# Two wide attentions: q and k parts cleared by DMA, and the value weights split later on GpSimd

### What does this kernel compute?

```python
mod = (_silu(L0_c) @ L0_wmod).reshape(L0_c.shape[0], 6, 1, -1)   # gives shift, scale and gate
h = _layernorm(x, axis=-1) * (1 + ca) + sa
x = x + ga * _L0_attn_ref(h, L0_attn_Wq, L0_attn_Wk, L0_attn_Wv, L0_attn_Wo, L0_attn_bo)
...
def _L0_attn_ref(x, Wq, Wk, Wv, Wo, bo):          # H, DH = 16, 64
    q = (x @ Wq).reshape(b, s, H, DH)
    k = (x @ Wk).reshape(b, s, H, DH)
    v = (x @ Wv).reshape(b, s, H, DH)
    scores = jnp.einsum('bqhd,bkhd->bhqk', q, k) * SCALE
    attn = jax.nn.softmax(scores, axis=-1)
    out = jnp.einsum('bhqk,bkhd->bqhd', attn, v).reshape(b, s, H * DH)
    return out @ Wo + bo
```

### Which lines change?

The two clears of `k_b` and `q_b` by GpSimd's memset are gone. SyncE issues two DMAs instead, behind those of the first weights and of the value weights, that copy the block of zeros `core.zeros` (128 x 512, in SBUF), repeated 4 and 5 times, into `k_b` and `q_b`. The users of the cleared tiles wait for these DMAs by a signal of their own. GpSimd also waits, before it splits the value weights, until VectorE has normalised its share of the last batch.

```diff
--- before.py
+++ after.py
@@ -347,7 +347,8 @@
          "ctx_made", "y_full", "y_gated", "x_added", "w_high", "w_split", "b_cleared",
          "wv_loaded", "wv_high", "wv_split", "h_high", "h_split", "v_psum", "v_by_act", "v_by_dve"))
     wslot = [signal(core, f"weights_slot{n}") for n in range(WS)]
-    CLEARS = 8
+    CLEARS = 6
+    parts_cleared = signal(core, "parts_cleared")
     V_JOBS = [(Q * b + q, c) for b in range(B) for c in range(2) for q in range(Q)]
     V_BANKS, V_FIRST = 3, 8
     Z_STEPS = Q if causal else Q - 1
@@ -410,6 +411,9 @@
 
                 load(0)
                 sp.dma_start(wv_s.rearrange("p c n -> p (c n)"), wv).then_inc(wv_loaded.sem, 16)
+                for parts in (q_b, k_b):
+                    sp.dma_start(parts[:].bitcast(F32), core.zeros[:].unsqueeze(1).broadcast_to(list(parts.shape)))\
+                      .then_inc(parts_cleared.sem, 16)
                 for g in range(1, WS):
                     load(g)
                 sp.dma_start(wo_sb[:], wo.rearrange("g f n -> f g n")).then_inc(loaded.sem, 16)
@@ -475,21 +479,22 @@
                     pool.tensor_tensor(wv_lo[:, c, :], wv_s[:, c, :], wv_hi[:, c, :].bitcast(F32), ALU.subtract)\
                         .then_inc(wv_split.sem, 1)
 
-                pool.memset(k_b[:].bitcast(F32), 0.0).then_inc(cleared.sem, 1)
                 split(0)
-                pool.memset(q_b[:].bitcast(F32), 0.0).then_inc(cleared.sem, 1)
+                pool.wait_ge(*ln.xn_dve(B))
                 pool.wait_ge(*wv_loaded(16))
                 split_values(0)
                 split_values(1)
                 split(1)
                 pool.wait_ge(*w_split(2))
+                pool.wait_ge(*parts_cleared(32))
                 for h in range(2):
-                    pool.wait_ge(*cleared(2 + h))
+                    if h:
+                        pool.wait_ge(*cleared(h))
                     pool.memset(k_b[max_rows(h), h::2, :].bitcast(F32), 1.0).then_inc(cleared.sem, 1)
-                pool.wait_ge(*cleared(4))
+                pool.wait_ge(*cleared(2))
                 pool.tensor_tensor(ident_r[:], core.ident[:], core.zeros[:, 0:P], ALU.add).then_inc(cleared.sem, 1)
                 pool.memset(to_rows[:], 0.0).then_inc(cleared.sem, 1)
-                pool.wait_ge(*cleared(6))
+                pool.wait_ge(*cleared(4))
                 for h in range(2):
                     pool.memset(to_rows[:, h, h * 16:h * 16 + 16], 1.0).then_inc(cleared.sem, 1)
                 pool.wait_ge(*loaded(32))
@@ -717,7 +722,7 @@
                     if b:
                         ln.modulate(act, b - 1)
                         high_of_h(b - 1)
-                act.wait_ge(*cleared(2))
+                act.wait_ge(*parts_cleared(32))
                 for h in range(2):
                     high_of_q(h)
                 ln.modulate(act, B - 1)
@@ -821,7 +826,7 @@
                         low_of_h(b - 2)
                 ln.normalise_first(dve, B - 1)
                 low_of_h(B - 2)
-                dve.wait_ge(*cleared(2))
+                dve.wait_ge(*parts_cleared(32))
                 for h in range(2):
                     low_of_q(h)
                 low_of_h(B - 1)
@@ -837,7 +842,7 @@
                q_high=NJ, k_high=NJ, q_made=NJ, k_made=NJ, s_full=NJ * Q, neg_max=NJ * Q, max_turned=NJ, max_placed=NJ,
                probs_full=NJ * Q, probs=NJ * Q, masked=NJ if causal else 0, z_step=NJ * (Z_STEPS - 1), z_summed=NJ, z_full=NG,
                z_inverse=NG, z_spread=128 * NG, o_full=NG, ctx_made=NG, y_full=NG, y_gated=B, x_added=B, w_high=NG, w_split=NG,
-               b_cleared=CLEARS, wv_loaded=16, wv_high=2, wv_split=2, h_high=B, h_split=B, v_psum=len(V_JOBS),
+               b_cleared=CLEARS, parts_cleared=32, wv_loaded=16, wv_high=2, wv_split=2, h_high=B, h_split=B, v_psum=len(V_JOBS),
                v_by_act=len(V_JOBS) // 2, v_by_dve=len(V_JOBS) // 2, **ln.ends)
```

### Where does the old version spend its time?

The page is one execution under the profiler, slowest core; times in us unless marked ns, Lnnn a source line. Parts: engine busy times, 40 slices in busy tenths (PEclk is TensorE's granted clock), DMA queues, the critical chain, the costliest instruction groups (busy, mean ns, idle before and its releaser), DMA issues. The chain is left out here.

```text
span 2205.1 us, 31698 instructions
## 1 busy us (share of the span) xinstructions
PE 1862.3 (84%) x10028; PEld 1224.4 (56%) x10028; DVE 1537.5 (70%) x2917; ACT 1205.3 (55%) x2148; POOL 987.8 (45%) x1672
## 2 busy tenths in 40 slices
PE   5999999996899889996799975599689999996470
PEld 4655555554788544443677753478566565554360
DVE  4777777775677766663688764599967777775752
ACT  3666666663788745553455552355566666662330
POOL 4466666663333223333333000133447777774435
PEclk8999999998899879995899987699899999998585
DMA  4033333222221100000311000134203333333252
GB/s 156 8 30 29 30 29 29 28 26 35 87 68 58 36 1 1 1 1 26 128 39 39 1 1 3 64 128 154 75 8 32 34 32 35 31 33 47 121 153 63
DMA packets 105882, 104.87 MB, mean 48 GB/s; under 512 B 20593, under 2 KB 88132, under 8 KB 105094
## 3 DMA queue, kind: packets, MB, share of 16 engines
q1 hardware_dynamic: 102406, 94.69, 21.6%
q0 software_dynamic: 3328, 8.33, 1.2%
HBM read 74.44 MB, written 11.80 MB: 39 GB/s over the span
## 5 line engine op out<-in xcount | busy, mean ns | idle before, releaser
L695 ACT ACTIVATE probs_t<-p_ps 128x512 f32<-128x512 f32 (+3 forms) x512 | 258.3, 517 | 214.1 <-PE p_ps L571 197.8
L761 DVE TENSOR_REDUCE neg_max<-s_ps 128x1 fp32r<-128x512 f32 (+3 forms) x512 | 296.3, 579 | 70.6 <-PE s_ps L554 43.9
L585 PE MATMUL o_ps<-probs_t,v 128*64 128x512 f32 (+3 forms) x1024 | 234.3, 537 | 2.3 <-POOL probs_t L447 2.2
L567 PE MATMUL p_ps<-q_parts,k_parts_a 128*128 128x512 f32 (+3 forms) x512 | 216.2, 422 | 0.0
L91 PE MATMUL up_ps<-h_high_e,w_high_e 128*128 128x512 f32 x488 | 200.8, 411 | 12.5 <-DVE product_e L2086 6.3
L1444 POOL TENSOR_TENSOR w_high_e<-w_slot_e,zeros 128x256 fp32r<-128x256 f32 (+1 forms) x110 | 84.5, 787 | 276.7 <-PE up_ps L93 174.4
L92 PE MATMUL up_ps<-h_low_e,w_high_e 128*128 128x512 f32 x488 | 196.5, 403 | 0.0
L93 PE MATMUL up_ps<-h_high_e,w_low_e 128*128 128x512 f32 x488 | 195.4, 400 | 0.0
L551 PE MATMUL s_ps<-k_parts_a,q_parts 128*128 128x512 f32 (+3 forms) x512 | 184.4, 360 | 11.9 <-DVE z_inverse L775 11.6
L571 PE MATMUL p_ps<-q_parts_b,k_parts_b 128*128 128x512 f32 (+3 forms) x512 | 186.2, 364 | 4.9 <-DVE q_parts_b L768 4.6
L567 PEld LDWEIGHTS p_ps<-q_parts,k_parts_a 128*128 128x128 f32 x512 | 97.3, 190 | 167.1 <-issue 87.4
(11 more groups left out here) (394 smaller groups left out, 4566.2 us busy)
## 6 DMA issues: line engine op xcount, KB each, us to landing
g_slot_e<-g_rows SPq DMA_DIRECT2D x66, 512.0 KB, 3.9
h_feat<-z_inverse SPq DMA_DIRECT2D x512, 32.0 KB, 2.8
slots_in<-zeros SPq DMA_DIRECT2D x16, 256.0 KB, 4.2
wq_slot<-l_wq SPq DMA_DIRECT2D x64, 64.0 KB, 2.3
wk_slot<-l_wk SPq DMA_DIRECT2D x64, 64.0 KB, 2.0
w_slot_e<-l_w SPq DMA_DIRECT2D x16, 256.0 KB, 4.2
sl_w<-l_w SPq DMA_DIRECT2D x4, 1024.0 KB, 9.8
se_xb<-slots_in SPq DMA_DIRECT2D x16, 256.0 KB, 4.3
```

The costliest lines, as they stand in the source:

```text
L567: pe.matmul(into, k_a[:, j % 4, i * P:(i + 1) * P], q_st[:, j % QR, seen(i)], start=True, stop=False)
L585: mm = pe.matmul(o_ps[half(h), g % 2, seen(c)], core.v[:, batch(g) * Q + c, f:f + DV], pt[:, j % 4, c, seen(c)], start=c == 0, stop=c == Q ...
L695: act.activation(pt[:, j % 4, i, seen(i)], p_ps[:, i % 2, seen(i)], ACT.Exp).then_inc(probs.sem, 1)
L761: dve.tensor_reduce(nm[:, j % 2, i:i + 1], s_ps[:, i % 2, 0:keys(i)], AX_X, ALU.max, negate=True)\
```

### How fast was the old version?

| | |
|---|---|
| median of 3 executions | 2214.0 us (2213.34 to 2216.58) |
| the profiled execution: its time | 2206.95 us |
| the profiled execution: its span | 2205.1 us |
| mean granted TensorE clock | 0.907 |
| TensorE busy | 1862.3 us (84%) |
| VectorE busy | 1537.5 us (70%) |
| ScalarE busy | 1205.3 us (55%) |
| GpSimd busy | 987.8 us (45%) |

### Faster or slower?

About level: a run takes 0.34% less time than it did.

The changed kernel takes 2206.22 us (2202.46 to 2210.26, 7 runs) against 2213.34 us (2213.11 to 2216.58, 7 runs) before: the ratio is 0.9966 with a 95% interval of 0.9954 to 0.9977, which is 7.5 us less (5.1 to 10.2). The forecast was 5.6 us less.

A forecast was written before the change was run, and what follows sets the result against it. In the wide attentions' heads TensorE mostly waits for the VectorE-ScalarE-VectorE chain, slowed while GpSimd works. 2 x 2.8 = 5.6 us off 2214.0 gives 2208.4, rounded to 2208.5 us, 8 times in 10 between 2204.5 and 2215.

The forecast's parts named there:

- the mis-sized term: Heads of both wide attentions: two normalisation pairs fall from about 2.75 to nearly 0.6 us; 2.8 us kept per attention.
- the next limit: Heads of the wide attentions: ScalarE's steps for each batch don't shrink and limit next, so 2.8 of 4.3 us is kept.
- The transfers: Clears by DMA: 2.36 MB at 394 GB/s take about 6 us, begin near 32 and land near 40 us, before 44.2.
- The way to a slower kernel: Transfers within SBUF at some 150 GB/s take 16 us, land near 48.5 us; time 2217 us; chance of slower 0.11.
- Value weights just in time: Head of the wide attention: the first half of the value split ends near 45.2 us, just before its use.
- It passes on: Windows after the heads follow in a fixed order of waits, so the heads' gain of 5.6 us reaches the kernel time.

### Why was the prediction right?

The forecast said that GpSimd's long operations stretch VectorE's normalisations at the start of both wide attentions, that taking them away shortens the start by 2.8 us each, and that the kernel gets 5.6 us faster. It got 7.5 us faster (ratio 0.9966, 0.9954 to 0.9977). The mechanism was shown; what the change would take off each start was put too small.

**Main cause.** GpSimd's memsets and value splits held up VectorE's normalisations in the heads. (A head is the time from VectorE's first statistics of an attention to its first copy of a value tile, 23.75 us in block 0 before and 19.92 us after.) With a memset and four additions put back on GpSimd that no engine waits for, the heads of the two attentions grew again by 2.99 and 3.07 us, the first two pairs of normalisations took 2.36 and 1.39 us instead of 0.81 and 0.60 us, and the ratio to the kernel before went from 0.9966 to 0.9987. The Trainium skill, page "SBUF — State Buffer", section "Who interferes with whom", says that VectorE and GpSimd share a pair of SBUF ports, that an instruction of one of them locks it for its whole length while the other stands still, and that tensor_scalar, the operation of the normalisations, is among those of VectorE that can take the pair. This case's traces agree: before the change, the second of two normalisations ended at 34.76 us, when the memset beside it had ended at 32.38 + 2.23 = 34.61 us. Not every operation is held: four statistics on VectorE took 0.85 us beside a value split and 0.86 us with GpSimd idle.

**Both parts of the change count, and they overlap.** The DMA clears alone gained 4.6 us, the later value split alone 4.0 us, together 7.5 us. The two heads together were shorter by 4.5, 3.6 and 7.3 us, so in the heads the parts overlap by 0.8 us; the timed gains are too rough to show an overlap. The first pair of normalisations is freed by the one, the second by the other (0.81 and 2.71 us with the DMA clears alone, 2.79 and 0.59 us with the later split alone, in block 0).

**The heads carry the sum.** The two heads fell by 3.83 + 3.51 = 7.3 us, where 2 x 2.8 = 5.6 us were forecast, and this is the mis-sized term. The forecast put the end of the last normalisation at 42.6 us and the first q part at 44.2 us. They came at 41.58 and 43.20 us. It counted only two slow pairs of normalisations in each head, which would give back 4.3 us, of which it kept 2.8 us. The trace of before has two more held operations in the head of block 0, the shift of the second batch (beside the value split) and the third pair (beside the split of the next weights, which now comes later):

```profile
36.12 1.10 DVE L258 SCALAR_TENSOR_TENSOR ctx_t<-ctx_t 128x4 f32<-128x4 f32 x1
...
41.53 1.56 DVE L261 TENSOR_SCALAR probs_t<-x_tok,ctx_t 128x128 f32<-128x128 f32 x2
```

They took 0.16 and 0.60 us after, so the three pairs and this shift together gave back 6.0 us of VectorE's time, of which 3.57 us came through to the end of the last normalisation (from 17.17 to 13.60 us after the first statistics). That ScalarE would become the next limit came about, and the 2.4 us that were lost fit it: in the head of block 0, VectorE's waits for ScalarE's high parts grew from 3.3 to 5.8 us in total. Its low part of the first batch didn't wait before (first fence); after, it waited as long as that of the second (second fence):

```profile
39.78 0.96 DVE L749 TENSOR_TENSOR h_low<-h_feat,h_high 128x512 fp32r<-128x512 f32 x1
```

```profile
36.37 0.69 DVE L754 TENSOR_TENSOR h_low<-h_feat,h_high 128x512 fp32r<-128x512 f32 x1 [1.74 <-ACT h_high L686]
...
40.09 0.69 DVE L754 TENSOR_TENSOR h_low<-h_feat,h_high 128x512 fp32r<-128x512 f32 x1 [1.75 <-ACT h_high L686]
```

For five kernels the gain in the heads, read from the traces, goes with the timed gain:

| what was changed | heads shorter by, us | timed gain, us |
|---|---|---|
| both parts, both blocks | 3.83 + 3.51 = 7.3 | 7.5 |
| DMA clears alone | 2.75 + 1.77 = 4.5 | 4.6 |
| both parts, block 0 alone | 3.83 - 0.01 = 3.8 | 4.4 |
| later value split alone | 2.00 + 1.64 = 3.6 | 4.0 |
| both parts, with idle work put back on GpSimd | 0.84 + 0.44 = 1.3 | 2.9 |

(Timed gain: one less the ratio, times 2214 us. Its intervals reach 2 to 3.5 us to either side, so the times alone can't put the three middle rows in order; the heads can.)

**The transfers.** Forecast: 394 GB/s, landed near 40 us, before their use. Measured in the queue: 366 to 408 GB/s from 31 to 37 us and 319 GB/s in the next 2 us, landed at 39.6 us in block 0. (The forecast's own sum, 6 us from near 32 us on, gives 38 us; the last 2 us had no term in it.) The way to a slower kernel, transfers at 150 GB/s that land at 48.5 us, didn't come about.

**Value weights just in time.** The first half of the split was forecast to end shortly before its use. It ended at 43.01 + 1.26 = 44.27 us, and TensorE had waited 1.16 us for it. This step missed, but it cost the head nothing: VectorE's first copy of a value tile waits for its low part of the last batch, not for TensorE, which had the tile ready before (ScalarE's first copy waited 0.47 us for TensorE). The collisions haven't all gone either. One now falls on VectorE's low part of the third batch (1.49 us instead of 0.69), where VectorE had time to spare: it stood idle 0.59 us before the low part of the last batch. That last low part took 1.02 us (1.27 us before), right ahead of the copy, so some 0.3 us are still lost there.

**It passes on.** The two attentions as a whole were 3.5 and 3.3 us shorter in the first pair of traces and 4.2 and 3.9 us in the second, so the windows behind the start neither lost the gain nor added much to it. With only one part of the change it passed on unevenly. The attention of block 0 was 4.1 us shorter with the DMA clears alone and 2.7 us with the later split alone, compared with the first trace of before, which is more than its head had gained (2.75 and 2.00 us); that of block 3 was shorter by only some 0.1 to 0.8 us where its head had gained 1.77 and 1.64 us. The windows of the first 60 us of that attention (window, busy us of PE, PEld, DVE, ACT, POOL, mean granted TensorE clock, DMA share, GB/s) for the changed kernel, the DMA clears alone and the later split alone:

```profile
1583.20:1643.20 60.00, 45.45 (x197) 32.65 (x197) 39.65 (x103) 38.90 (x73) 29.61 (x52) 0.83 0.22 69
```

```profile
1582.60:1642.60 60.00, 43.46 (x181) 31.85 (x182) 40.98 (x98) 37.32 (x70) 28.83 (x51) 0.80 0.22 69
```

```profile
1578.80:1638.80 60.00, 43.44 (x181) 31.66 (x182) 39.21 (x98) 37.36 (x70) 32.47 (x53) 0.80 0.10 30
```

TensorE's mean granted clock was 0.83 in the first and 0.80 in the others, that is, 0.03 x 60 / 0.5 = some 3.6 us more at the lower of its two levels of 1.2 and 2.4 GHz. That goes the right way for the missing 0.8 to 1.7 us, but the kernel before had 0.83 in one trace and 0.80 in the other there, and its attention was only 0.5 us longer with the latter. So this remainder stays open.

**What the spans hid.** In the first pair of traces the changed kernel was 2.9 us longer (2208.0 against 2205.1 us), since the unchanged block 1 took 569.2 us against 558.0 us, at a granted clock of 0.88 against 0.90. In a second pair it was 2203.1 against 2211.0 us, with 561.4 and 565.7 us in block 1. So block 1 worked against the change in the first pair of traces and for it in the second, while the two attentions together were shorter by 6.8 and 8.1 us. Over eight traces block 1 took the longer the earlier it began, with small exceptions (558.0 us from 751.9 us on, 569.6 us from 745.5 us on). Whether a change that shortens what lies ahead pays a part of that back in block 1 stays open.

### What carries over to other kernels?

When VectorE's operations on SBUF vary with no change of shape (here 0.6 to 2.8 us for the same pair), look at what GpSimd does at that time, even if nobody waits for it; then clear tiles by DMA from a block of zeros, and let GpSimd's bulk work wait until the chain on VectorE is through. Compare stages, not spans, where a stage without any change moves by as much between two executions of one kernel (7.7 us) as the change is worth (7.5 us).

### What did the runs show that was not expected?

- Block 1 of this kernel took 557.8 to 569.6 us in eight traces, with the same instructions; the granted TensorE clock over it was 0.90 where it took 558.0 us and 0.88 where it took 569.2 us.
- With the two clears in the queue, SyncE needed longer to issue the DMAs behind them: 1.2 to 1.7 us each instead of 0.43 us, as in this part of the changed kernel's timeline. It did no harm in the changed kernel, where the weights behind are wanted late.

```profile
30.70 1.69 SPq L399 DMA_DIRECT2D wq_slot<-l_wq  x1
...
32.43 1.22 SPq L400 DMA_DIRECT2D wk_slot<-l_wk  x1
```

- Operations of 4 columns are held as well: 0.83 us for a tensor_scalar of 128x4 beside the additions put back on GpSimd, and 1.10 us for a scalar_tensor_tensor of 128x4 beside the value split in the kernel before, against 0.17 and 0.16 us alone.
